# Regrouped loads, a last batch in two halves and new engine orders in an eight-core two-layer attention and experts kernel

## The chip, the cores and the metric

The kernel runs on 8 cores of one Trainium2 chip, four to a die. Each core takes 4 of 32 batch elements and nothing passes between cores. The time is that of the slowest core in device microseconds, the median of the runs shown.

## The reference, cut to what matters

`x` and `ctx` are 32 x 128 x 256 in fp32. Four residual blocks follow each other, called a, b, c and d with e in the kernel:

```
a: x = x + tanh(g0) * (decay_mask * (rot(ln(x) Wq) rot(ctx Wk)^T)) (ctx Wv)      # one retention head of 256
b: x = x + tanh(g1) * sum over the top 2 of 8 experts of share_e * (ln(x) We_e^T + be_e)
c: x = x + tanh(g2) * (attention of 16 heads of 16, queries from ln(x), keys from ctx, values ctx itself) Wc + bc
d/e: weights of q, k, v are mixed from the top 2 of 4 experts, chosen by a router on the mean token;
     x = x + tanh(g3) * (self-attention of 16 heads of 16 on ln(x)) Wo + bo
```

## The kernel before, in words

All constants and inputs lie in one array `data` of 128 partitions in DRAM and come into one tile `held` in SBUF. `LOADS` says which of them make one DMA; the Sync engine issues the DMAs in the order of its list in `SCHEDULE`, one semaphore for each. So `LOADS` sets what lands together, and the list in which order.

Everything else is a list too. `SCHEDULE` has one list of steps for each engine, and an entry such as `b_m2.1` is step `b_m2` for batch element 1 (there are four, 0 to 3). Each engine works off its list in order; a step begins with the waits for its inputs, so a step that waits holds all that is listed behind it. `BANK` gives each product of TensorE one of eight banks of PSUM; before it writes a bank, TensorE waits for the reader of the product that had the bank before it (`claim`). Tiles in SBUF are mostly double, by the parity of the batch element.

The steps, by stage:

- `idle`: two products of 128 columns from a zeroed tile, ahead of the first load.
- a: `a_k`, `a_q`, `a_v` project; `a_k` and `a_q` on VectorE multiply by the rotation tables and `a_ka`, `a_qa` add the two halves of the rotation (on VectorE or GpSimd); `a_st`, `a_ag` are the layer norm's statistics, `a_ve`, `a_rs` the root on GpSimd, `a_nm` the normalisation, `a_tr` its transposes; `a_r` the scores, `a_o` the output.
- b: the same norm and transposes; `b_g` and `b_g0` to `b_g4`, `b_e`, `b_w0` to `b_w2`, `b_w`, `b_be` are the gate; `b_m0` to `b_m3` the products with four pairs of experts. These run in fp32r in three passes, each operand split into a high and a low part: `we_hi` (ScalarE) and `we_lo` (VectorE or GpSimd) for the weights of a pair, `b_hi` and `b_lo` for x. `b_m0a` and `b_m0b` (VectorE) add the results into x.
- c: norm, `c_q`, `c_k`, scores `c_s` (four banks), score maxima `c_m0` to `c_m3`, `c_mh`, `c_ml`, `c_mt` (the maxima transposed), the scores again transposed with the maxima taken off (`c_ua`, `c_ub`, four banks), exponents `c_p0` to `c_p3` on ScalarE, `c_v` the values, `c_z0` to `c_z3` the division and turning, `c_o` the output.
- d: norm, router `d_h`, `d_lg`, mixing of the weights `d_c0` to `d_c2` (VectorE), projections `d_q`, `d_k`, `d_v`. e: as c, from those, with `e_b` for the bias of the last output.

Steps that exist in the code without being in the old lists: `e_p0a` to `e_p3b`, `e_va`, `e_vb`, `e_z0a` to `e_z3b`, `e_oa`, `e_ob`, which do the exponents, values, division and output for heads 0, 1 and 2, 3 of each group one after the other.

Of the kernel before, what the change touches and what calls it, by code (L numbers as in the profile page):

```python
# [24 lines left out]
E1 = 4  # L25
# [29 lines left out]
    "q1": [("wq1", KT * D)],  # L55
    "vp": [("vp0", H * BLK), ("vp1", H * BLK), ("vp2", H * BLK), ("vp3", H * BLK)],
    "c1": [("wc1", KT * D), ("wh", KT * P), ("wo", KT * D)],
    "mix": [("wx", E1 * 3 * KT * D)],
# [19 lines left out]
        b_e.1 b_hi.1 we_hi3.0 b_w.0 b_w.1 c_k.1 b_tr.2 b_tr.3 b_hi.2 b_e.2 b_e.3 b_w.2 c_tr.0 b_hi.3 c_k.2 c_q.0 b_w.3 c_tr.1 c_q.1
        c_mt.0 c_p0.0 c_p1.0 c_p2.0 c_p3.0 c_mt.1 c_tr.2 c_q.2 c_p0.1 c_p1.1 c_p2.1 c_p3.1 c_tr.3 c_k.3 c_q.3 c_mt.2 d_tr.0 c_p0.2
        c_p1.2 c_p2.2 c_p3.2 d_e.0 c_mt.3 c_p0.3 d_tr.1 c_p1.3 c_p2.3 c_p3.3 d_q.0 d_e.1 d_k.0 d_tr.2 d_k.1 d_q.1 d_v.0 d_v.1 d_e.2  # L80
        d_tr.3 e_mt.0 e_p0.0 e_p1.0 e_p2.0 e_p3.0 d_q.2 d_e.3 e_mt.1 d_k.2 e_p0.1 e_p1.1 e_p2.1 e_p3.1 d_q.3 d_k.3 d_v.2 e_mt.2
# [1193 lines left out]
```

## Time and profile before

| | |
|---|---|
| median of 3 runs | 128.07 us (127.97 to 128.86) |
| the profiled execution | 128.5 us, span of its slowest core 126.7 us |
| spans of the 8 cores | 125.5 to 126.7 us |
| busy on the slowest core: TensorE, VectorE, ScalarE, GpSimd | 116.5, 99.4, 56.1, 38.7 us |
| weight loads of TensorE | 97.2 us, beside the products |
| DMA | 10.89 MB, nearly all in the first 35 us |

The span runs from the first to the last instruction of a core. A share of busy time is an average over stages with different limits. In rows, PE is TensorE, PEld its weight loads, DVE VectorE, ACT ScalarE, POOL GpSimd and SP the Sync engine; SPq, DVEq are sequencers. A name as `a_kt` is a tile of the program and L950 a line of it.

### The profile page before, as it was taken

Reading aid. Unit: us, or ns where it says so; the run is one execution under the profiler, and the core shown is the slowest. Engines: PE = TensorE matmul, PEld = TensorE weight load, DVE = VectorE, ACT = ScalarE, POOL = GpSimd, SP = SyncE. Lnnn points to the kernel's source line nnn. Section 1 sums busy time; section 2 is a strip of 40 time slices with the busy share of each in tenths; the row PEclk is TensorE's granted clock in tenths of the full one; section 3 lists DMA queues with packets and bytes.
Section 4 is the critical chain, followed back from the end, with each engine's and each line's share of the span. In section 5 each row is a group of like instructions: output and inputs, shape, how many; then the busy total and the mean of one; then the engine's idle time right before and its main releaser. Section 6 shows DMA issues by size and latency. Waiting matters only on the chain.

```text
span 126.7 us, 3590 instructions; the slowest of 8 cores (125.5 to 126.7 us)
## 1 busy us (share of the span) xinstructions
PE 116.5 (92%) x1264; PEld 97.2 (77%) x1264; DVE 99.4 (78%) x321; ACT 56.1 (44%) x152; POOL 38.7 (31%) x77
## 2 busy tenths in 40 slices
...
GB/s 82 202 278 294 302 321 319 359 349 357 287 59 5 0 3 5 0 0 0 5 5 0 0 5 0 5 3 0 0 5 0 0 5 10 0 0 5 0 83 83
DMA packets 3185, 10.89 MB, mean 86 GB/s; under 512 B 352, under 2 KB 1120, under 8 KB 2912
## 3 DMA queue, kind: packets, MB, share of 16 engines
...
q8 instruction: 10, 0.16, 0.5%
...
## 4 chain that ended last, share of the span: by engine, by line
PE 65%; DVE 14%; issue 8%; DMA 7%; SPq 2%; DVEq 1%; POOL 1%; ACT 0%
PE bank L950 40%; PE bank L983 7%; DMA held<-data 7%; PE bank L993 6%; PE bank L1010 6%; DVE held L760 3%; PE bank L955 3%; PE bank L1000 2%; SPq L319 2%; PE bank L1123 1%; DVE held L606 1%; DVE b_wt L738 1%; DVE e_ty L788 1%; DVEq L301 1%; DVE e_smx L767 1%
## 5 line engine op out<-in xcount | busy, mean ns | idle before, releaser
L452 ACT ACTIVATE held<-bank 128x512 f32<-128x512 f32 x32 | 16.7, 607 | 11.0 <-PE bank L1000 10.8
L760 DVE SCALAR_TENSOR_TENSOR held<-bank,b_wt,held 128x256 f32<-128x256 f32 x32 | 15.3, 480 | 1.5 <-PE bank L950 0.2
L950 PE MATMUL bank<-held 128*128 128x128 f32 (+1 forms) x80 | 13.5, 315 | 1.5 <-DMA held<-data 1.5
L950 PEld LDWEIGHTS bank<-held 128*128 128x128 f32 x80 | 11.5, 204 | 2.2 <-DMA held<-data 1.8
L950 PE MATMUL bank<-we_h,b_th 128*128 128x512 f32 x32 | 11.6, 445 | 0.0
L950 PE MATMUL bank<-we_h,b_tl 128*128 128x512 f32 x32 | 10.2, 398 | 0.0
L767 DVE TENSOR_REDUCE c_smx<-bank 128x4 f32<-128x512 f32 x16 | 10.1, 680 | 0.1
L950 PE MATMUL bank<-we_l,b_th 128*128 128x512 f32 x32 | 10.1, 397 | 0.0
L767 DVE TENSOR_REDUCE e_smx<-bank 128x4 f32<-128x512 f32 x16 | 10.0, 679 | 0.1
L942 DVE SCALAR_TENSOR_TENSOR d_wx<-held,d_e 128x512 f32 x12 | 8.7, 741 | 1.8 <-issue 0.9
L950 PE MATMUL bank<-d_t,d_wx 128*128 128x128 f32 x64 | 8.9, 284 | 0.0
L417 POOL TENSOR_TENSOR e_zy<-e_ty,e_rz 128x128 f32<-128x128 f32 x4 | 1.5, 402 | 22.9 <-DVE e_rz L794 22.9
L950 PEld LDWEIGHTS bank<-d_t,d_wx 128*128 128x128 f32 x64 | 7.7, 192 | 0.4 <-issue 0.3
L370 POOL TENSOR_TENSOR c_rstd<-c_mv,held 128x1 f32<-128x1 f32 x4 | 0.8, 206 | 22.2 <-DVE c_mv L654 22.2
L950 PEld LDWEIGHTS bank<-we_h,b_tl 128*128 128x128 f32 x32 | 6.1, 192 | 1.4
L950 PEld LDWEIGHTS bank<-we_l,b_th 128*128 128x128 f32 x32 | 6.1, 190 | 1.5
L474 ACT ACTIVATE e_km<-bank,d_bx,d_sc 128x128 f32<-128x128 f32 x16 | 6.0, 456 | 2.0 <-PE bank L950 2.0
L647 DVE BATCH_NORM_STATS2 a_stats<-held 128x6 f32<-128x256 f32 x4 | 1.7, 427 | 6.2 <-DMA held<-data 6.2
L474 ACT ACTIVATE c_km<-bank,held 128x128 f32<-128x128 f32 x16 | 6.0, 468 | 0.5 <-PE bank L950 0.5
L950 PEld LDWEIGHTS bank<-we_h,b_th 128*128 128x128 f32 x32 | 5.4, 196 | 1.0 <-issue 0.4
L993 PE MATMUL bank<-e_qt,e_km 32*128 32x128 f32 x128 | 4.7, 282 | 1.6 <-ACT e_mxt L445 0.7
L950 PE MATMUL bank<-nothing 128*128 128x128 f32 x24 | 5.1, 408 | 1.0 <-DVE nothing L621 1.0
...
## 6 DMA issues: line engine op xcount, KB each, us to landing
...
held<-data SPq DMA_DIRECT2D x4, 512.0 KB, 11.7
held<-data SPq DMA_DIRECT2D x5, 256.0 KB, 9.1
held<-data SPq DMA_DIRECT2D x3, 384.0 KB, 8.7
...
```

The costliest lines, as they stand in the source:

```text
L319: sp.dma_start(held[:, at:end], data_in[:, at:end]).then_inc(sem[f"loaded_{name}"], 16)
L452: nc.scalar.activation(pt[s][g][:, :, :], tiles(psum(f"{s}_u{g}", t)), ACT.Exp).then_inc(sem[f"{s}_u.free"], 1)
L474: last = nc.scalar.activation(dst[:, m, odd], psum(step, t)[:, m * P:(m + 1) * P], ACT.Identity, bias=bk[:, odd, m:m + 1], scale=scale[:, ...
L760: nc.vector.scalar_tensor_tensor(stream[t], psum(s[:4], t)[:, i * D:(i + 1) * D], b_wt[now][:, e:e + 1], stream[t], ALU.mult, ALU.add).the ...
L767: nc.vector.tensor_reduce(mx[k][now][:, GH * g:GH * (g + 1)], tiles(psum(f"{k}_s{g}", t)), axis=AX.X, op=ALU.max, negate=True).then_inc(se ...
L942: nc.vector.scalar_tensor_tensor(d_wx[:, j], expert(chosen[t][1], j), d_e[now][:, 0:1], expert(chosen[t][0], j), ALU.mult, ALU.add).then_i ...
L950: return nc.tensor.matmul(dst, lhs, rhs, start=k == 0, stop=k == last)
L955: ins = nc.tensor.transpose(dst[:, m], part, ident)
L983: ins = nc.tensor.matmul(psum(f"{s}_s{g}", t)[:, m * D:(m + 1) * D], qt[s][t % TWO][rows(g), m], keys[rows(g), m].rearrange("p o k -> p (o ...
L993: nc.tensor.matmul(psum(f"{s}_u{g}", t)[:, j * P:(j + 1) * P], keys[rows(g), j // 2, j % 2], qt[s][t % TWO][rows(g), j // 2], start=j == 0 ...
L1000: ins = nc.tensor.matmul(psum(f"{s}_u{g}", t)[:, j * P:(j + 1) * P], sel[rows(g), j], mxt[s][rows(g), :], start=False, stop=j == GH - 1, t ...
L1010: ins = nc.tensor.matmul(psum(product, t)[rows(g), n * P:(n + 1) * P], values[:, h], pt[s][g][:, j], start=True, stop=True, tile_position= ...
```

## The change

Three things in the data, and new lists. The four contexts without `ctxt0` make one load (`ctx`), `x1` and `x2` another; `decay` goes with the query weights, `wq1` with the heads' copies of the context, `wc1`, `wh` and `wo` with the expert weights: 16 loads instead of 18, the contexts issued first. The last batch element's closing attention is listed in its halves. The low parts of pairs 1 and 3 (`we_lo1`, `we_lo3`) are on GpSimd instead of pair 0's, and two of the low parts of x (`b_lo.1`, `b_lo.2`); two of the divisions `c_z2` go to GpSimd, the normalisations `c_nm` and three of four `a_ka` to VectorE. Four idle steps stand ahead instead of six. All lists have new orders and all products new banks. The lists and `BANK` are cut here to what the text speaks of; no function changes.

```diff
 LOADS = {
     "ctx0": [("ctxt0", KT * P), ("wk0", KT * D)],
+    "ctx": [("ctxt1", KT * P), ("ctxt2", KT * P), ("ctxt3", KT * P)],
     "x0": [("x0", D), ("ident", P), ("eps", 2)],
-    "q": [("wq0", KT * D), ("turn_q", 2 * P)],
-    "x1": [("x1", D), ("ctxt1", KT * P), ("decay", P)],
+    "q": [("wq0", KT * D), ("turn_q", 2 * P), ("decay", P)],
+    "x1": [("x1", D), ("x2", D)],
+    "x3": [("x3", D)],
-    "x2": [("x2", D), ("ctxt2", KT * P)],
-    "x3": [("x3", D), ("ctxt3", KT * P)],
-    "q1": [("wq1", KT * D)],
-    "vp": [("vp0", H * BLK), ("vp1", H * BLK), ("vp2", H * BLK), ("vp3", H * BLK)],
-    "c1": [("wc1", KT * D), ("wh", KT * P), ("wo", KT * D)],
-    "mix": [("wx", E1 * 3 * KT * D)],
+    "vp": [("wq1", KT * D), ("vp0", H * BLK), ("vp1", H * BLK), ("vp2", H * BLK), ("vp3", H * BLK)],
+    "mix": [("wc1", KT * D), ("wh", KT * P), ("wo", KT * D), ("wx", E1 * 3 * KT * D)],
 pe, the start
-        idle.0 idle.1 idle.2 idle.3 idle.4 idle.5 a_k.0 a_tr.0 a_k.1 a_k.2 a_tr.1 a_q.0 a_q.1 a_k.3 a_r.0 a_v.0 a_v.1 a_r.1 a_tr.2
-        a_tr.3 a_o.0 a_o.1 a_q.2 a_v.2 a_v.3 a_q.3 c_k.0 b_tr.0 b_tr.1 c_k.1 b_g.0 b_g.1 c_k.2 a_r.2 a_r.3 b_m1.0 a_o.2 a_o.3 b_w.0
+        idle.0 idle.1 idle.2 idle.3 a_k.0 a_k.1 a_k.2 a_k.3 a_tr.0 a_v.0 a_v.1 a_tr.1 a_q.0 a_tr.2 a_q.1 a_q.2 a_v.2 a_v.3 a_r.0
+        a_r.1 a_tr.3 a_o.0 a_o.1 c_k.0 c_k.1 a_q.3 b_tr.0 b_tr.1 a_r.2 b_g.0 b_g.1 b_m2.0 b_m1.0 a_r.3 b_w.0 a_o.2 a_o.3 b_be.0
...
 pe, the end
-        d_v.1 d_tr.3 e_s.1 e_mt.0 e_ua.0 e_ub.0 d_h.3 d_k.2 d_q.2 d_lg.3 e_v.0 e_mt.1 e_ua.1 e_ub.1 d_q.3 e_s.2 d_k.3 d_v.2 e_v.1
-        e_s.3 e_mt.2 e_ua.2 e_ub.2 e_ua.3 e_mt.3 d_v.3 e_ub.3 e_v.2 e_o.0 e_o.1 e_v.3 e_o.2 e_b.3 e_o.3
+        d_tr.3 e_s.1 e_mt.0 d_h.3 e_ua.0 e_ub.0 d_lg.3 d_q.2 d_k.2 e_v.0 e_mt.1 e_ua.1 e_ub.1 e_s.2 d_q.3 d_k.3 d_v.2 e_v.1 e_mt.2
+        e_s.3 e_ua.2 e_ub.2 d_v.3 e_ua.3 e_mt.3 e_v.2 e_ub.3 e_o.0 e_o.1 e_va.3 e_vb.3 e_b.3 e_o.2 e_oa.3 e_ob.3
...
 act, the end
-        e_p0.2 e_p1.2 e_p2.2 e_mt.3 e_p3.2 e_yb.0 e_yb.1 d_v.3 e_p0.3 e_p1.3 e_p2.3 e_p3.3 e_yb.2
+        e_p0.2 e_p1.2 e_p2.2 e_p3.2 e_yb.0 e_yb.1 e_mt.3 d_v.3 e_p0a.3 e_p1a.3 e_p2a.3 e_p3a.3 e_p0b.3 e_p1b.3 e_p2b.3 e_p3b.3
+        e_yb.2
 dve, the start and the end
-        warm.0 a_st.0 a_ag.0 a_nm.0 a_st.1 a_ag.1 a_k.0 a_st.2 a_nm.1 a_ag.2 a_k.1 a_st.3 a_q.0 a_ag.3 a_qa.0 a_q.1 a_nm.2 a_qa.1
-        a_k.2 a_ka.2 a_r.0 a_r.1 a_k.3 a_o.0 a_o.1 b_st.0 b_st.1 a_q.2 b_ag.0 b_ag.1 we_lo1.0 b_nm.0 a_qa.2 b_nm.1 a_q.3 b_lo.0
+        warm.0 a_st.0 a_k.0 a_ag.0 a_st.1 a_nm.0 a_st.2 a_ag.1 a_ag.2 a_ka.0 a_nm.1 a_k.1 a_nm.2 a_st.3 a_ka.1 a_q.0 a_qa.0 a_q.1
+        a_ag.3 a_k.2 a_qa.1 we_lo0.0 a_r.0 a_r.1 a_q.2 a_o.0 a_o.1 b_st.0 b_st.1 b_ag.0 b_ag.1 a_qa.2 b_nm.0 b_nm.1 we_lo2.0 b_lo.0
...
-        e_m1.3 e_m2.3 e_m3.3 d_c2.3 e_mh.3 e_ml.3 e_z1.1 e_z3.0 e_z2.1 e_z3.1 e_z0.2 e_z1.2 e_z3.2 e_o.0 e_o.1 e_z0.3 e_z1.3 e_z2.3
-        e_z3.3 e_o.2 e_o.3
+        e_z3.0 e_m0.3 e_m1.3 e_m2.3 e_m3.3 e_mh.3 e_z1.1 e_ml.3 e_z2.1 e_z3.1 e_z0.2 e_z1.2 e_z3.2 e_o.0 e_o.1 e_z0a.3 e_z0b.3
+        e_z1a.3 e_z2a.3 e_z1b.3 e_z3a.3 e_z2b.3 e_z3b.3 e_o.2 e_o.3
 pool
-        a_ve.0 a_rs.0 a_ve.1 a_rs.1 a_ka.0 a_ka.1 fill.0 a_ve.2 a_ve.3 a_rs.2 a_rs.3 a_nm.3 we_lo0.0 a_ka.3 b_ve.0 b_ve.1 b_rs.0
-        b_rs.1 a_qa.3 b_ve.2 b_ve.3 b_rs.2 b_rs.3 select.0 c_ve.0 c_rs.0 c_ve.1 c_rs.1 c_nm.1 c_ve.2 c_rs.2 c_nm.2 c_xb.0
+        a_ve.0 a_rs.0 a_ve.1 a_ve.2 a_rs.1 a_rs.2 fill.0 a_ve.3 a_rs.3 a_nm.3 we_lo1.0 a_ka.2 b_ve.0 b_ve.1 b_rs.0 b_rs.1 a_qa.3
+        we_lo3.0 b_lo.1 b_ve.2 b_ve.3 b_rs.2 b_rs.3 b_lo.2 select.0 c_ve.0 c_rs.0 c_ve.1 c_rs.1 c_ve.2 c_rs.2 c_xb.0 c_ve.3 c_xb.1
+        c_rs.3 c_z2.0 d_xb.0 c_xb.2 d_ve.0 d_rs.0 c_xb.3 d_ve.1 d_rs.1 d_nm.1 d_ve.2 d_rs.2 d_nm.2 c_z2.3 d_ve.3 d_rs.3 d_nm.3
...
 sp
-        in_x0.0 in_ctx0.0 in_x1.0 in_turn.0 in_x2.0 in_q.0 in_x3.0 in_v.0 in_we0.0 in_we1.0 in_q1.0 in_we2.0 in_k1.0 in_vp.0
-        in_we3.0 in_rows.0 in_mix.0 in_c1.0 e_out.0 e_out.1 e_out.2 e_out.3
+        in_ctx0.0 in_ctx.0 in_x0.0 in_turn.0 in_x1.0 in_v.0 in_x3.0 in_q.0 in_we0.0 in_we1.0 in_k1.0 in_we2.0 in_rows.0 in_we3.0
+        in_vp.0 in_mix.0 e_out.0 e_out.1 e_out.2 e_out.3
 BANK
-    "e_mt": "5 4 5 3", "e_u": "6245 3570 3705 4612", "e_s": "4176 0137 4123 4612"
+    "e_mt": "2 0 3 3", "e_u": "1025 3257 2315 7624", "e_s": "1536 5437 1064 0764"
```

## Rows read from the trace of the kernel before

**Rows 1.** The page, busy time, share of the span and instructions of each engine.

```profile
PE 116.5 (92%) x1264; PEld 97.2 (77%) x1264; DVE 99.4 (78%) x321; ACT 56.1 (44%) x152; POOL 38.7 (31%) x77
```

**Rows 2.** Spans and mean granted clock by core, core 5.

```profile
core 5: 125.5 us, clock 0.992
```

**Rows 3.** Busy time by stage, core 1: stretch, then each engine's, granted clock, DMA share, GB/s.

```profile
12.00:30.00 18.00, 18.00 (x121) 17.12 (x121) 14.41 (x54) 8.73 (x21) 10.66 (x24) 0.87 1.02 329
30.00:45.00 15.00, 14.99 (x72) 12.13 (x71) 13.95 (x58) 3.77 (x12) 5.03 (x10) 0.97 0.32 116
45.00:78.00 33.00, 32.46 (x388) 25.44 (x386) 28.84 (x72) 14.27 (x41) 9.48 (x16) 1.00 0.01 2
78.00:110.00 32.00, 29.69 (x446) 24.91 (x449) 27.92 (x102) 20.42 (x60) 8.26 (x13) 1.00 0.01 3
```

**Rows 4.** Chain that ended last: start, us, what; its first and sixth load.

```profile
0.73 0.38 SPq L319
...
3.04 8.68 DMA held<-data
```

**Rows 5.** DMA issues: count, KB, us from issue to landing; x0, ctx0, x2.

```profile
held<-data SPq DMA_DIRECT2D x1, 193.0 KB, 2.7
...
held<-data SPq DMA_DIRECT2D x1, 384.0 KB, 5.3
...
held<-data SPq DMA_DIRECT2D x1, 256.0 KB, 7.3
```

**Rows 6.** TensorE's timeline, core 1: start, us, work, count, idle before and its releaser.

```profile
1.04 5.14 PE L950 MATMUL bank<-nothing 128*128 128x128 f32 x24 [1.04 <-DVE nothing L621]
...
11.77 2.05 PE L950 MATMUL bank<-a_t,held 128*128 128x128 f32 x16 [0.48 <-DMA held<-data]
...
28.73 0.80 PE L950 MATMUL bank<-we_h,b_th 128*128 128x512 f32 x2
...
45.95 0.41 PE L955 MATMUL bank<-held,c_xn 128*128 128x128 f32 x2 [0.34 <-DVE c_xn L661]
```

**Rows 7.** TensorE's timeline, core 5.

```profile
11.15 2.05 PE L950 MATMUL bank<-a_t,held 128*128 128x128 f32 x16 [0.22 <-DMA held<-data]
...
27.49 0.71 PE L950 MATMUL bank<-we_h,b_th 128*128 128x512 f32 x2
...
44.69 0.41 PE L955 MATMUL bank<-held,c_xn 128*128 128x128 f32 x2 [0.34 <-DVE c_xn L661]
```

**Rows 8.** VectorE's timeline, core 1, 15 to 22 us.

```profile
15.09 0.40 DVE L661 TENSOR_SCALAR a_xn<-held,a_mv,a_rstd 128x256 f32<-128x256 f32 x1
15.41 0.28 DVE L675 TENSOR_TENSOR a_qt<-a_qtab 128x128 f32<-128x128 f32 x1
...
20.00 0.76 DVE L614 TENSOR_TENSOR a_qtab<-bank,held 128x256 f32<-128x256 f32 x2
...
20.82 1.19 DVE L637 TENSOR_TENSOR we_l<-held,we_h 128x1024 fp32r<-128x1024 f32 x1
```

**Rows 9.** GpSimd's timeline, core 1, 15 to 23 us.

```profile
15.67 1.32 POOL L381 TENSOR_SCALAR a_xn<-held,a_mv,a_rstd 128x256 f32<-128x256 f32 x1 [0.43 <-POOL a_rstd L374]
17.48 2.37 POOL L364 TENSOR_TENSOR we_l<-held,we_h 128x1024 fp32r<-128x1024 f32 x1 [0.48 <-ACT we_h L445]
...
20.98 1.22 POOL L370 TENSOR_TENSOR b_rstd<-b_mv,held 128x1 f32<-128x1 f32 x2 [0.30 <-DVE b_mv L654]
```

**Rows 10.** TensorE's timeline, core 1, holes after 78 us.

```profile
82.08 0.41 PE L955 MATMUL bank<-held,d_xn 128*128 128x128 f32 x2 [0.45 <-POOL d_xn L381]
...
97.41 1.12 PE L993 MATMUL bank<-e_qt,e_km 32*128 32x128 f32 x29 [0.67 <-ACT e_mxt L445]
...
111.64 1.12 PE L993 MATMUL bank<-e_qt,e_km 32*128 32x128 f32 x29 [0.67 <-DVE e_smx L767]
...
119.66 1.08 PE L1010 MATMUL bank<-held,e_vp 128*32 128x128 f32 x32 [0.37 <-issue]
...
122.86 1.13 PE L950 MATMUL bank<-held,e_yt 128*128 128x256 f32 x4 [0.20 <-DVE e_yt L816]
```

More of the change, by code:

```diff
@@ new lines @@
+        a_r.1 a_tr.3 a_o.0 a_o.1 c_k.0 c_k.1 a_q.3 b_tr.0 b_tr.1 a_r.2 b_g.0 b_g.1 b_m2.0 b_m1.0 a_r.3 b_w.0 a_o.2 a_o.3 b_be.0
+        b_m0.0 b_m3.0 b_w.1 b_m0.1 b_be.1 b_tr.2 b_tr.3 b_m1.1 b_g.2 b_g.3 b_m2.1 b_m3.1 b_m1.2 b_m0.2 b_w.2 b_w.3 b_m2.2 c_tr.0
+        b_be.2 b_be.3 c_tr.1 c_q.0 c_q.1 c_s.0 b_m3.2 c_s.1 b_m0.3 c_mt.0 b_m1.3 c_ua.0 c_ub.0 c_k.2 b_m2.3 c_tr.2 c_mt.1 b_m3.3
+        c_q.2 c_v.0 c_ua.1 c_ub.1 c_s.2 c_tr.3 c_k.3 c_v.1 c_q.3 c_o.0 c_mt.2 c_s.3 c_ua.2 c_ub.2 c_o.1 d_tr.0 c_v.2 d_h.0 c_ua.3
@@ L78 @@
[L78 to L81, printed above, removed]
@@ L82 @@
-        e_p0.2 e_p1.2 e_p2.2 e_mt.3 e_p3.2 e_yb.0 e_yb.1 d_v.3 e_p0.3 e_p1.3 e_p2.3 e_p3.3 e_yb.2
+        a_tr.0 a_v.0 a_tr.1 a_tr.2 we_hi0.0 a_v.1 a_v.2 gates.0 we_hi1.0 we_hi2.0 a_tr.3 b_tr.0 b_tr.1 b_hi.0 a_v.3 b_hi.1 b_e.0
+        b_e.1 we_hi3.0 b_w.0 c_k.0 b_w.1 c_k.1 b_tr.2 b_tr.3 b_hi.2 b_hi.3 b_e.2 b_e.3 b_w.2 b_w.3 c_tr.0 c_tr.1 c_q.0 c_q.1 c_mt.0
+        c_p0.0 c_p1.0 c_p2.0 c_k.2 c_p3.0 c_mt.1 c_tr.2 c_q.2 c_p0.1 c_p1.1 c_p2.1 c_p3.1 c_tr.3 c_k.3 c_q.3 c_mt.2 c_p0.2 c_p1.2
+        c_p2.2 c_p3.2 d_tr.0 c_mt.3 d_tr.1 d_e.0 c_p0.3 c_p1.3 c_p2.3 c_p3.3 d_e.1 d_tr.2 d_k.0 d_q.0 d_k.1 d_q.1 d_v.0 d_v.1 d_tr.3
```

36 lines of the change are left out of this document (16 added, 20 removed), and 12 rows, old and new, of the table BANK.

## The prediction, made before the changed kernel was run

> **What bounds the kernel now.** I read the page's busy shares first, then spans and clocks by core, then busy time by stage, then the chain of waits, and last the engines' timelines at each hole of TensorE.
>
> TensorE is busy 92% of the span and VectorE 78%; ScalarE and GpSimd have room [rows 1]. The stage table shows where TensorE is not busy: never from 12 to 45 us, 0.5 us in 45 to 78 and 2.3 us in 78 to 110 [rows 3]. VectorE is at 13.95 of 15 us in 30 to 45 and 27.92 of 32 in 78 to 110, so it is the co-bound of both. The chain of waits says the same: loads until 11.7 us [rows 4], TensorE from there, VectorE between 29 and 46 us, then mostly TensorE. The granted clock on core 1 is 0.87 of the upper level, 2.4 GHz, in 12 to 30 us; core 5 has a span of 125.5 us, 1.2 less than core 1, at a mean clock of 0.992 [rows 2, 3].
>
> The change alters hardly any of TensorE's work, so the time can move in four places only: the start, the gate stage (20 to 45 us), the holes after 78 us, and the tail. The profiled execution took 128.5 us, 1.8 us more than its span and 0.4 above the median of 128.07; I add up differences and take them off the median.
>
> **1. The start.** Landing times are issue plus time to landing. SyncE issues a load every 0.46 us (the first at 0.73, the sixth at 3.04 [rows 4]). With the bytes ahead of each load and in it: 193 KB landed at 3.4 us, 577 at 6.5, 1326 at 9.9 and 1710 (the query weights) at 11.7 [rows 4, 5]. Placed on that curve by their cumulative bytes, the new loads land so (estimates): ctx0 (384 KB) 4.9 us, the other three contexts (768) 7.3, x0 (961) 8.2, turn (1134) 9.0, x1 with x2 (1390) 10.2, wv0 (1646) 11.4, wq0 (2222) 13.1, when the value weights, with the same bytes ahead, landed before. In the new order TensorE runs its four idle steps to 4.5 us (24 matmuls took 5.14 us, 16 take 3.4 [rows 6]), waits 0.4 us, has the four key projections done by 10.4 us (1.0 us for eight matmuls, as the query projections took [rows 6]), and then waits for x0 through VectorE: statistics at 8.2; the key rotation (0.76 us [rows 8]) that now stands ahead of the aggregation holds it until turn's landing plus 0.7; normalised x at 11.3. The value projections then cover the wait for wq0: the first query projection starts at about 13.6 us, against 11.8 before. By then four key and two value projections are done (2.9 us more of work than before at 11.8, when three key ones were), so the start is worth 2.9 - 1.8 = 1.1 us. VectorE now takes three of the four key rotations' second steps, two more than before, 0.4 us each (two instructions of 0.28 that overlap [rows 8]).
>
> **2. From there to the first expert matmul.** VectorE is the limit here. From 12.8 us its new list, at the spacings of the old one (rotation 0.67 us, second step 0.40, normalise 0.32, low part 1.12, residual 0.43), runs without a hole to the statistics of the first two batches, 22.1 us. GpSimd now does the low part of pair 1 ahead of its second step and the b statistics: 2.37 us [rows 9], from 19.6 to 22.0, then 0.9, then four short instructions of 1.1. Queued behind it are the reciprocal roots of the first two batches, and VectorE, TensorE's transposes and all expert steps wait for them: normalised x at 24.0 instead of 22.8 us. Then two normalisations, the low part of pair 2 (1.19 us [rows 8]) and the first low part of x: the first expert matmul at 26.4 us. Before it was at 28.73 on core 1 and 27.49 on core 5 [rows 6, 7], with one key projection and one retention product more behind it (1.45 us at full clock, 1.75 at the granted one), so at equal work 27.0 and 26.05. Core 1, whose start was the later one, gains 0.6 us; core 5, whose loads land earlier (query projections from 11.15 us against 11.77 [rows 6, 7]), would be at 26.0 and gains nothing: of the 1.1 us of the start about half stays on the slowest core. The two ends: -0.7 (all of the early order's gain on the slow cores) and +1.0 (next paragraph). I take -0.2.
>
> The +1.0 is a wait between VectorE and GpSimd. At 20.98 us two additions of one element per partition took GpSimd 1.22 us, where GpSimd's short instructions beside it take a fifth of that; they ended just after VectorE's 1.19 us low part of 20.82 [rows 8, 9]. In the new order VectorE's low part of pair 0 (17.8 to 18.9 us) meets GpSimd's last normalisation of stage a, 1.32 us [rows 9], which would end 1.0 us later, and with it the last transposes, the low part of pair 1 and the b statistics. The Trainium skill ("SBUF — State Buffer", Who interferes with whom) has it that a VectorE instruction with two inputs in SBUF and a GpSimd instruction exclude each other: the later one waits for the whole of the first; the trace agrees with its 1.22 us. By that rule step 2 would come to +0.4 us on core 1 and +1.0 on core 5; it speaks against moving low parts to GpSimd.
>
> **3. Gate and expert stage, to 45 us.** VectorE loses one low part of weights (1.1 us), two of x (0.67) and the scaling of two bias rows (0.65, moved to near 70 us), and gains 0.8 of second steps; net 1.6 us less in the stage where it ran 93% [rows 3]. TensorE had only small holes there: none on core 1 until a 0.34 us wait at 45.95 us for the c normalisation [rows 3, 6]. So -0.3 us, between -0.5 and, if the low part of pair 3 on GpSimd (2.4 us, due about 33 us) is late for its expert step, +1.0. The three c normalisations that return to VectorE (0.40 us each, 0.32 from start to start [rows 8]) fall where VectorE has 4 us of idle time (28.84 of 33 busy [rows 3]); without that cover they cost 1.0 us.
>
> **4. The holes after 78 us.** The holes of 0.2 us and more, each told on its row of TensorE's timeline, are ten: 0.30, 0.45, 0.29, 0.20, 0.28, 0.67, 0.67, 0.25, 0.37, 0.20, sum 3.68 (five of the ten: [rows 10]). What the new order does to them: the 0.45 (transposes waiting for GpSimd's normalisation) goes, as statistics now follow the residual at once; of the 0.67 at 97.41 us (the shift matrix and the next scores share bank 5 before, and also bank 2 after) 0.3 is filled by a router product put between; the 0.67 at 111.64 goes, since the transpose now stands a whole score step ahead; the 0.25 (second scores after the score maxima) goes, since the values' projection is put ahead of them. That is 1.67. VectorE, 87% busy [rows 3], cannot follow all of it, and two reciprocal products now go through GpSimd, slower and with two hand-overs, one of them queued behind a normalisation there of some 1.3 us [rows 9], and the last c output waits for it. I take half, -0.8; ends -1.7 and +0.8.
>
> **5. The tail.** Eight activations of half size replace four, so the first half of the values product can start before the last exponent, and VectorE's closing steps run on one half while TensorE works on the other. Yet between 117.4 us, when the last shift and the product before last are done, and 124.0, the end of the last output, TensorE has two outputs, the last values, output 2, the bias and output 3 to run: 6.6 us with holes of 0.37 and 0.20 [rows 10], 6.05 us of work. What is late next is TensorE itself, so only its holes go: at most -0.57, least 0 (a late second half); I take -0.4.
>
> **Sum:** -0.2 - 0.3 - 0.8 - 0.4 = -1.7 us. Each step was worked with unit times and no waits that I did not see, and a new order of 300 VectorE steps brings some: each hole of the old order is about 0.3 us, and I allow two, +0.6. Forecast -1.1 us: about 127.0 us.
>
> **Rivals.** (a) *The late holes close too and VectorE follows*: step 4 at -1.7, step 2 at -0.7, no new holes: -3.1, about 125.0 to 125.9 us. For it: 2.3 us of holes in 78 to 110, some plainly from banks. Against: VectorE's 87%. (b) *The gains move rather than add*: the front is VectorE's anyway, half of step 5 stays, holes reappear: -0.2, about 127.9. For it: TensorE is busy 92% and VectorE co-bound at both ends. (c) *Slower, GpSimd as the new gate*: low parts of 2.4 us stand ahead of the b statistics and collide with VectorE as in the 1.22 us row [rows 9]; step 2 at +1.0, step 3 at +1.0, since pair 3 is late and the product banks stay full, steps 4 and 5 at -0.4 together: +1.6, about 129.7. It decides if the normalised x of batch 0 comes after 25.2 us. (d) *The split does nothing*, as TensorE's queue of outputs hides it: forecast plus 0.4, 127.4, inside the forecast's own range.
>
> **How the numbers follow.** Forecast with (d), 126.3 to 127.6: 0.42. (b), to 128.5: 0.20. (a): 0.22. (c): 0.16. About 1% (1.28 us) is what a measurement of this kernel can tell from no change. Faster by over 1% needs 126.8 or less: all of (a) and 0.18 of the forecast's 0.42, together 0.40. Slower (over 129.35): 0.12, of (c). Same: 0.48. The range leaves out the best part of (a) and the worst of (c): 125.3 to 129.3. The likeliest time is 127.0.
>
> **What would show it.** Right: the first query projection near 13.6 us with eight key and value steps ahead; the first expert matmul at 26 to 27 us; no 0.67 us hole near 110 us; the last output's matmul follows output 2 without a hole. Wrong: contexts landing after 8 us; GpSimd's last a normalisation ending after 20 us (then (c)); TensorE idle over 0.5 us in 20 to 35 us; c outputs waiting for GpSimd's product; holes over 3 us after 78 us. A deeper or longer fall of the clock would hide the gain: core 1, at 0.87 in 12 to 30 us, took 34.2 us from the first query projection to the first c transposes, core 5 33.5 [rows 3, 6, 7].

## The result, and the profile after

The changed kernel is slower, by about 2%. It takes 131.18 us (median of 4 runs, 130.33 to 132.31) and the kernel before 128.37 us beside it (4 runs, 127.97 to 128.86); the ratio is 1.0205, 95% interval 1.017 to 1.024. (Ratios, here and below, leave out slow executions: those with a whole die longer at a lower clock, and those over 1.5% above the same kernel's fastest.) I had forecast 127.0 us and a range that ended at 129.3. The profiled execution took 132.3 us. On its slowest core TensorE is busy as long as before, 116.9 us against 116.5 [rows 1], but in a span 3.8 us longer:

```profile
PE 116.9 (90%) x1256; PEld 97.0 (74%) x1256; DVE 100.9 (77%) x324; ACT 56.2 (43%) x156; POOL 38.8 (30%) x77
```

Spans and mean granted clock by core:

```profile
core 0: 127.1 us, clock 0.994
core 1: 130.5 us, clock 0.968
...
core 3: 128.2 us, clock 0.980
...
core 5: 128.9 us, clock 0.965
```

Two things are to be seen. Even the shortest cores have 127 us, where before the longest had 126.7. And three cores are 1.1 to 3.4 us longer than core 0. So two losses stack up: one on all cores, one on some. I read the first on core 0, which has only the first. TensorE's timeline there (start, us, work, count, idle before and its releaser):

```profile
4.50 1.06 PE L949 MATMUL bank<-held 128*128 128x128 f32 x8
6.45 2.94 PE L949 MATMUL bank<-held 128*128 128x128 f32 x24 [0.90 <-DMA held<-data]
10.86 0.41 PE L954 MATMUL bank<-held,a_xn 128*128 128x128 f32 x2 [1.47 <-DVE a_xn L660]
...
13.06 1.06 PE L949 MATMUL bank<-a_t,held 128*128 128x128 f32 x8
...
20.43 0.46 PE L954 MATMUL bank<-held,a_xn 128*128 128x128 f32 x2 [1.31 <-POOL a_xn L380]
...
27.17 0.70 PE L949 MATMUL bank<-we_h,b_th 128*128 128x512 f32 x2
...
31.43 0.30 PE L1073 MATMUL bank<-held,b_wt 128*128 128x128 f32 x1 [0.79 <-DVE b_wt L737]
...
33.89 0.67 PE L949 MATMUL bank<-a_v,a_ret 128*128 128x256 f32 x2 [1.66 <-DVE a_ret L682]
```

(Lines stand one lower than before: L949 is L950 there.) The start is as forecast, with the query projection at 13.06 us. Then come holes that the kernel before did not have: 1.31 us ahead of the last a transposes, 0.79 ahead of the gate weights, 1.66 ahead of an a output. What VectorE and GpSimd do at the first and the last of them:

```profile
17.97 1.22 DVE L636 TENSOR_TENSOR we_l<-held,we_h 128x1024 fp32r<-128x1024 f32 x1
...
30.43 0.16 DVE L723 TENSOR_TENSOR b_s<-b_e 128x1 f32<-128x1 f32 x1
...
31.20 2.31 DVE L723 TENSOR_TENSOR b_s<-b_e 128x1 f32<-128x1 f32 x1
33.43 0.15 DVE L724 TENSOR_TENSOR b_we<-b_e,b_mask 128x8 f32<-128x8 f32 x1
33.51 0.28 DVE L682 TENSOR_TENSOR a_ret<-bank,held 128x128 f32<-128x128 f32 x1
```

```profile
18.02 2.27 POOL L380 TENSOR_SCALAR a_xn<-held,a_mv,a_rstd 128x256 f32<-128x256 f32 x1
20.26 2.35 POOL L363 TENSOR_TENSOR we_l<-held,we_h 128x1024 fp32r<-128x1024 f32 x1
...
31.14 2.36 POOL L363 TENSOR_TENSOR we_l<-held,we_h 128x1024 fp32r<-128x1024 f32 x1 [2.45 <-ACT we_h L444]
```

The first collision: VectorE's low part begins at 17.97 us, GpSimd's normalisation 0.05 later, and takes 2.27 us where before it took 1.32 [rows 9]. The second goes the other way. GpSimd's low part of pair 3 begins at 31.14 us, and VectorE's addition of one number per partition, 0.06 us behind it, lasts 2.31 us: until GpSimd is done. The same addition for batch 0 took 0.16. The decay product behind it waits, and TensorE for that.

The second loss is in the granted clock. Core 1, and core 0 for comparison (stretch, then TensorE's, its loads', VectorE's, ScalarE's and GpSimd's busy time, granted clock, DMA share, GB/s):

```profile
core 1 of [0, 1, 2, 3, 4, 5, 6, 7], span 130.5 us
30.00:45.00 15.00, 12.56 (x48) 9.78 (x46) 11.73 (x39) 5.83 (x16) 4.99 (x7) 0.77 0.31 108
...
78.00:110.00 32.00, 29.01 (x452) 24.30 (x455) 27.89 (x101) 18.11 (x57) 10.13 (x16) 1.00 0.01 2
...
32.00:34.00 2.00, 0.80 (x3) 0.42 (x3) 2.00 (x1) 1.56 (x5) 2.00 (x1) 0.96 1.01 342
34.00:36.00 2.00, 1.45 (x4) 1.21 (x5) 1.06 (x5) 0.11 (x1) 0.84 (x2) 0.50 0.25 104
36.00:38.00 2.00, 2.00 (x6) 1.62 (x5) 1.58 (x7) 0.00 (x0) 0.19 (x1) 0.50 0.00 0
38.00:40.00 2.00, 2.00 (x6) 1.52 (x6) 0.77 (x2) 0.00 (x0) 0.00 (x0) 0.50 0.00 0
...
core 0 of [0, 1, 2, 3, 4, 5, 6, 7], span 127.1 us
32.00:34.00 2.00, 0.34 (x3) 0.14 (x2) 2.00 (x4) 1.45 (x5) 2.00 (x2) 1.00 1.04 356
34.00:36.00 2.00, 2.00 (x10) 1.68 (x11) 1.58 (x7) 0.00 (x0) 0.22 (x2) 1.00 0.26 104
36.00:38.00 2.00, 2.00 (x11) 1.58 (x10) 1.91 (x6) 0.06 (x1) 0.55 (x3) 1.00 0.00 0
```

The stage of 30 to 45 us, in which TensorE was busy 14.99 of 15 us at 0.97 [rows 3], now has 12.56 at 0.77; the stage after 78 us has 29.01 of 32 where it had 29.69. Behind the two holes core 1 is granted 0.50, the lower level (1.2 GHz), for over 6 us. From 36 to 38 us it is as busy as core 0 and does 6 matmuls, core 0 does 11. Cores 3 and 5 fell too; cores 0, 2, 4, 6 and 7, whose holes there were as long (1.5 to 1.7 us), did not. In the profiled execution of the kernel before no core was ever at 0.50; the 0.81 seen there on all cores at some time between 16 and 33 us is seen after, too.

### The profile page after: what moved, and what is told of

It is laid out like the page before. It is cut to its first block, busy times and chain, and to the rows that moved or that the text cites. A ratio compares the mean times of both kernels' runs of the same rounds, so it can differ in the third digit from the quotient of the medians.

```text
span 130.5 us, 3582 instructions; the slowest of 8 cores (126.9 to 130.5 us)
## 1 busy us (share of the span) xinstructions
PE 116.9 (90%) x1256; PEld 97.0 (74%) x1256; DVE 100.9 (77%) x324; ACT 56.2 (43%) x156; POOL 38.8 (30%) x77
## 4 chain that ended last, share of the span: by engine, by line
PE 65%; DVE 11%; issue 8%; POOL 5%; DMA 5%; ACT 1%; SPq 1%; DVEq 1%; POOLq 0%; ACTq 0%
PE bank L949 40%; PE bank L982 7%; PE bank L1009 6%; PE bank L992 6%; DMA held<-data 5%; PE bank L954 3%; PE bank L999 2%; DVE b_s L723 2%; POOL a_xn L380 2%; POOL a_rstd L373 1%; DVE a_ktab L613 1%; DVE c_smx L766 1%; SPq L318 1%; PE bank L1122 1%; DVE held L605 1%
## 5 line engine op out<-in xcount | busy, mean ns | idle before, releaser
L451 ACT ACTIVATE held<-bank 128x512 f32<-128x512 f32 x28 | 14.7, 602 | 11.8 <-PE bank L999 11.8
L949 PE MATMUL bank<-held 128*128 128x128 f32 (+1 forms) x80 | 12.9, 317 | 0.0
L949 PE MATMUL bank<-we_h,b_th 128*128 128x512 f32 x32 | 12.1, 463 | 0.0
L949 PEld LDWEIGHTS bank<-held 128*128 128x128 f32 x80 | 11.5, 208 | 0.8
L949 PE MATMUL bank<-we_h,b_tl 128*128 128x512 f32 x32 | 10.9, 424 | 0.0
L766 DVE TENSOR_REDUCE e_smx<-bank 128x4 f32<-128x512 f32 x16 | 10.2, 682 | 0.6 <-PE bank L982 0.6
L949 PE MATMUL bank<-we_l,b_th 128*128 128x512 f32 x32 | 10.5, 410 | 0.0
L766 DVE TENSOR_REDUCE c_smx<-bank 128x4 f32<-128x512 f32 x16 | 10.2, 679 | 0.3 <-PE bank L982 0.3
L949 PE MATMUL bank<-d_t,d_wx 128*128 128x128 f32 x64 | 8.5, 281 | 0.4 <-DVE d_wx L941 0.4
L949 PEld LDWEIGHTS bank<-d_t,d_wx 128*128 128x128 f32 x64 | 7.7, 192 | 1.3 <-issue 0.8
L949 PEld LDWEIGHTS bank<-we_h,b_tl 128*128 128x128 f32 x32 | 6.6, 206 | 1.6
L949 PEld LDWEIGHTS bank<-we_l,b_th 128*128 128x128 f32 x32 | 6.5, 202 | 1.7
L444 ACT ACTIVATE a_t<-bank 128x256 f32<-128x256 f32 x4 | 1.5, 384 | 12.9 <-PE bank L954 12.9
L949 PEld LDWEIGHTS bank<-we_h,b_th 128*128 128x128 f32 x32 | 5.8, 207 | 1.7 <-issue 0.7
## 6 DMA issues: line engine op xcount, KB each, us to landing
out<-e_out SPq DMA_DIRECT2D x4, 128.0 KB, 1.8
```

The source lines that it names most:

```text
L451: nc.scalar.activation(pt[s][g][:, :, :], tiles(psum(f"{s}_u{g}", t)), ACT.Exp).then_inc(sem[f"{s}_u.free"], 1)
L766: nc.vector.tensor_reduce(mx[k][now][:, GH * g:GH * (g + 1)], tiles(psum(f"{k}_s{g}", t)), axis=AX.X, op=ALU.max, negate=True).then_inc(se ...
L949: return nc.tensor.matmul(dst, lhs, rhs, start=k == 0, stop=k == last)
```

## The experiments

All kernels were timed beside the kernel before, mostly at 127.1 to 127.4 us on the chips used. I name the theories: **A**, a VectorE instruction with two inputs in SBUF and a GpSimd instruction wait for each other, and where they meet lies the loss on all cores; **C**, TensorE's hole behind it lets the granted clock fall, and that is the loss on some.

**The changed kernel once more.**

> The changed kernel as it is, for a comparison on the same chip. All theories: 2% slower than before; cores whose granted clock never falls to 0.50 near 127.1 us of span, some cores at 0.50 for 3 to 6 us from about 34 us on, and these 1.3 to 3.4 us longer.

130.46 us (130.32 to 131.82, 4 runs), ratio 1.0283 (1.0222 to 1.0345). Six cores have 127.1 to 127.5 us, the two that fell to 0.50 behind the second collision 128.5. Core 1 fell between 27 and 28 us, behind the first hole (1.32 us, to 20.35 us) and one of 0.57 us at 24.87, and still has 127.3: it was back before the second hole, which swallowed its lateness.

**The gate step late.** VectorE's `b_w0.1`, which holds the addition, goes behind four steps that have a bank or one input:

```diff
-b_w0.1 a_r.3 a_o.2 a_o.3 b_st.2 b_st.3 b_w1.1
+a_r.3 a_o.2 a_o.3 b_st.2 b_st.3 b_w0.1 b_w1.1
```

> One VectorE step moved: the two small gate products of batch 1 (two inputs in SBUF) stand behind the residuals and statistics of batches 2 and 3 instead of ahead of the last decay product; GpSimd's low part of pair 3 stays. Theory A (a VectorE instruction with both inputs in SBUF cannot run while GpSimd's low part runs; one with an input in PSUM, or one input, can): the 2.31 us addition is back at 0.16 us, TensorE's hole of 1.66 us ahead of the last output of stage a falls under 0.4, undisturbed spans fall by 1.5 us to about 125.6. Theory B (the stretched addition is the DMA traffic's, or a hidden wait for the exponents): whatever VectorE does beside the low part is slow, the hole stays above 1.2 us and spans stay above 126.8. Theory C (the fall of TensorE's clock to 0.50 follows from the holes at 31 to 34 us): no core goes to 0.50, and the slowest core is within 1 us of the others; without C, some cores still go to 0.50. Time by A and C 0.995 to 1.005 of before.

127.92 us (127.71 to 128.47, 7 runs), ratio 1.0055 (1.003 to 1.0079). VectorE:

```profile
30.74 0.28 DVE L682 TENSOR_TENSOR a_ret<-bank,held 128x128 f32<-128x128 f32 x1
...
33.40 0.37 DVE L723 TENSOR_TENSOR b_s<-b_e 128x1 f32<-128x1 f32 x1
```

GpSimd's low part runs from 30.68 for 2.38 us here as well. Beside it the decay product, one of whose inputs lies in a bank, takes its usual 0.28. One moved step gives 2.5 us back, and no core falls in the profiled execution. In three of the seven executions one core still had a mean clock of 0.986 or 0.987, so a rare fall is left without the second collision.

**The statistics early.** `a_ag.3` directly behind `a_st.3` on VectorE, so that GpSimd normalises before VectorE's low part begins:

```diff
-a_st.3 a_ka.1 a_q.0 a_qa.0 a_q.1 a_ag.3
+a_st.3 a_ag.3 a_ka.1 a_q.0 a_qa.0 a_q.1
```

> One VectorE step moved: the aggregation of batch 3's statistics in stage a stands directly behind its statistics, four steps earlier, so that GpSimd's normalisation of batch 3 is done before VectorE's low part of pair 0 starts. Theory A: that normalisation takes 1.3 us instead of 2.27, TensorE's hole of 1.3 us at 20 us falls under 0.3, everything up to the first expert product comes 0.8 to 1.0 us earlier; the end gains less, 0.3 to 1.0 us, as the hole at 34 us is tied to ScalarE's and GpSimd's pair 3. Rival (VectorE's own list bounds the stage, the normalisation is hidden): the hole moves to another step and spans change by under 0.2 us. The falls to 0.50 stay.

129.88 us (129.31 to 130.55, 4 runs), ratio 1.0206 (1.014 to 1.0272). The normalisation:

```profile
15.73 1.43 POOL L380 TENSOR_SCALAR a_xn<-held,a_mv,a_rstd 128x256 f32<-128x256 f32 x1
```

The 1.31 us hole is gone and cores that do not fall have 126.0 us instead of 127.3. But the second collision stands (2.31 us), and five of eight cores fall behind it.

**Both moves.**

> Both moves. Theory A with C: undisturbed spans 124.7 us, no core at 0.50, time 0.985 to 0.997 of before, that is what the forecast had without the two collisions (127.0 us). If the two gains do not add (VectorE's list is next), 1.00 of before.

126.97 us (126.62 to 128.37, 10 runs), ratio 1.0003 (0.9966 to 1.004). The two collisions and what follows them are the whole 3% that the rerun lost, and without them the change is worth nothing. Three of the ten executions, at 128.0 to 128.4 us, had one core at 0.986 or 0.987. The first c transposes start at 46.5 to 47.6 us instead of 49.4 to 49.8, still behind 43.6 to 44.7 with the old front (the kernel with the split alone, below); both kernels list other work ahead of them, so only their ends compare.

**Pair 3 back on VectorE.**

```diff
 pool
-we_lo3.0 b_lo.1
+b_lo.1
 dve
-b_st.3 b_w1.1
+b_st.3 we_lo3.0 b_w1.1
```

> The changed kernel with one part undone: the low part of pair 3 back on VectorE, behind b_st.3, and not on GpSimd; b_w0.1 stays where it was, ahead of a_r.3. Theory A (VectorE's addition b_s waits for GpSimd's two-input product in flight, not for anything in VectorE's own list): b_s takes 0.16 us again, the 1.65 us hole goes, no core's granted clock falls to 0.50 after 32 us; the first collision (a_xn 2.27 us, hole of 1.31) stays and with it a rare fall near 28 us; VectorE has 1.2 us more in a stage where it is nearly full, so 128.0 to 128.8 us. Rival (the place of b_w0.1 in the order is at fault, whatever GpSimd does): a VectorE step near 31 us stays at 2 us or more and the time at 130.

128.77 us (128.66 to 128.86, 4 runs), ratio 1.0121 (1.0103 to 1.0139). `b_w0.1` stands where the change put it:

```profile
31.14 0.15 DVE L723 TENSOR_TENSOR b_s<-b_e 128x1 f32<-128x1 f32 x1
...
33.71 1.21 DVE L636 TENSOR_TENSOR we_l<-held,we_h 128x1024 fp32r<-128x1024 f32 x1
```

So it is GpSimd's instruction that held VectorE, not VectorE's own order. Theory A holds in both directions: GpSimd's low part held VectorE here, and VectorE's low part held GpSimd's normalisation at the first collision. VectorE pays 1.2 us for the low part, and TensorE then waits 0.62 us for it.

**A collision put into the kernel before.** It had the same low part on GpSimd, 2.37 us long, and lost nothing, since VectorE had only steps with an input in a bank or a single input beside it (core 1, [rows 9] has GpSimd's at 17.48 us):

```profile
16.60 0.29 DVE L675 TENSOR_TENSOR a_kt<-a_ktab 128x128 f32<-128x128 f32 x1
16.80 0.28 DVE L676 TENSOR_TENSOR a_kt<-a_ktab 128x128 f32<-128x128 f32 x1
...
17.58 0.74 DVE L614 TENSOR_TENSOR a_ktab<-bank,held 128x256 f32<-128x256 f32 x2
18.48 0.93 DVE L606 SCALAR_TENSOR_TENSOR held<-bank,tg,held 128x256 f32<-128x256 f32 x2 [0.16 <-PE bank L950]
19.33 0.74 DVE L647 BATCH_NORM_STATS2 b_stats<-held 128x6 f32<-128x256 f32 x2
```

The first two lines are instructions with both inputs in SBUF too, and they run inside GpSimd's normalisation of 15.67 to 16.99 us [rows 9], which reads one tensor and one number per partition: they took their usual time. So theory A is shown for GpSimd's two-input low part, and for a normalisation that starts behind VectorE's low part, and not for every such pair.

Two decay products moved ahead bring a two-input instruction into the low part's time:

```diff
-a_k.2 a_ka.2 a_r.0 a_r.1 a_k.3
+a_r.0 a_r.1 a_k.2 a_ka.2 a_k.3
```

> The kernel before with VectorE's two decay products a_r.0 and a_r.1 listed ahead of the key rotation a_k.2, a_ka.2 instead of behind it. Nothing is added. It puts the two additions of a_ka.2 (both inputs in SBUF, 0.28 us each) into the 2.37 us in which GpSimd computes the low part of pair 0, where the kernel before has only VectorE steps with an input in a bank or with one input. Theory A: the first addition starts near 18 us and lasts until GpSimd is done near 19.9, 1.5 to 2 us; the residuals of a, the b statistics and TensorE behind them come 1 to 1.5 us later, so 128.0 to 128.7 us where before takes 127.3, and on some cores the granted clock may fall after TensorE's hole. Rival (an order of its own is free, blocking is particular to the gate's one-element steps or to the changed kernel): 0.28 us each, time within 0.3 us of before.

133.06 us (132.78 to 133.92, 4 runs), ratio 1.0485 (1.0431 to 1.0538): the largest loss of the study, from an edit that adds no work. VectorE, GpSimd and TensorE on core 0:

```profile
16.39 0.29 DVE L683 TENSOR_TENSOR a_ret<-bank,held 128x128 f32<-128x128 f32 x1 [1.25 <-PE bank L950]
...
17.38 1.63 DVE L675 TENSOR_TENSOR a_kt<-a_ktab 128x128 f32<-128x128 f32 x1
18.93 0.28 DVE L676 TENSOR_TENSOR a_kt<-a_ktab 128x128 f32<-128x128 f32 x1
```

```profile
16.49 2.37 POOL L364 TENSOR_TENSOR we_l<-held,we_h 128x1024 fp32r<-128x1024 f32 x1 [0.46 <-ACT we_h L445]
```

```profile
24.73 0.41 PE L955 MATMUL bank<-held,b_xn 128*128 128x128 f32 x2 [2.23 <-DVE b_xn L661]
```

The first half of the rotation's second step, `a_ka.2`, lasts from 17.38 to 19.01, while GpSimd ends at 18.86. That is 1.35 us over its 0.28. The move has a second price that has nothing to do with GpSimd: ahead of the second decay product VectorE waits 1.25 us for TensorE, a wait that the key rotation filled in the old order. Together they are the 2.6 us by which the first normalised x of stage b is late (24.18 us, against 21.56 on core 0 of the kernel with the split alone, whose front is the old one). So the collision is shown, and is about half of the lateness; the hole behind both is 2.23 us. Then four of eight cores fall, although all eight have that hole. They have 129.7 to 131.0 us, the others 126.9 to 128.3. I had put 1 to 1.5 us on it: the collision was right, VectorE's own wait was not foreseen, and the fall had been a "may".

**Idle products in the hole.** The decisive pair for theory C: the same kernel with 16 products from the zeroed tile where TensorE stood still.

```diff
-c_k.0 b_tr.0
+c_k.0 idle.6 idle.7 idle.8 idle.9 b_tr.0
```

> The kernel before with the same two decay products moved as in the dose run (133.06 us, four of eight cores at a granted clock of 0.50 for 6 to 10 us), and four more idle steps (16 products of 128 columns, 2.1 us at the upper clock) in TensorE's list ahead of the first b transposes, where the dose run has its 2.23 us hole. The collisions and the lateness of the b statistics stay; only TensorE is busy meanwhile. Theory C (the fall comes from TensorE standing still): no core shows 0.50, all eight spans are those of the dose run's undisturbed cores, 126.9 to 127.7 us, and the time is 128.7 to 129.6. Rival (the fall comes with the collision or the late loads themselves): half of the cores fall again and the time is above 131.

130.02 us (129.82 to 130.12, 4 runs), ratio 1.0213 (1.018 to 1.0245). Core 0 without and with them:

```profile
25.00:27.00 2.00, 1.68 (x10) 1.57 (x9) 1.10 (x4) 1.22 (x4) 0.87 (x2) 0.53 0.91 294
27.00:29.00 2.00, 2.00 (x12) 2.00 (x11) 0.47 (x2) 2.00 (x5) 0.00 (x0) 0.50 1.12 406
```

```profile
25.00:27.00 2.00, 1.62 (x16) 1.64 (x16) 1.35 (x4) 1.55 (x4) 0.87 (x2) 1.00 1.06 321
27.00:29.00 2.00, 2.00 (x20) 2.00 (x20) 1.75 (x6) 1.86 (x5) 0.00 (x0) 1.00 1.06 356
```

20 matmuls instead of 12 in the same 2 us. No core has a mean clock under 0.996 in any of the four executions, all spans are 127.1 to 128.2 us, and useless work makes the kernel 3 us faster. The collision, VectorE's own wait and their lateness are still there, at 2.1%. It ended 0.4 us above my upper bound, as two holes of 0.35 and 0.38 us stay behind the filler. That the falls behind this hole come from TensorE standing still is shown here; why one core falls and its neighbour with the same hole does not stays open, and so does the cause of the rare falls (see the last run).

**The same in the changed kernel.** Three idle steps where it has its 1.66 us hole:

```diff
-a_o.2 a_o.3
+a_o.2 idle.4 idle.5 idle.6 a_o.3
```

> The changed kernel with both collisions left in, and three more idle steps (12 products of 128 columns, 1.6 us at the upper clock) in TensorE's list between the outputs of batches 2 and 3 of stage a, where it has its 1.65 us hole; nothing else. Theory C (the fall of the granted clock to 0.50 comes from TensorE's holes behind the two collisions): the hole closes, no core shows 0.50 after 30 us, all cores end within about 0.4 us of 127.2 us, and the time is 128.6 to 129.2 us against 130.5 of the unchanged list. Rival (the fall comes from something else, such as the chip's load at the end of the transfers): cores with a mean clock of 0.985 stay, and the time stays at 130 us or more. The holes' own price stays in either case, so neither theory has the kernel reach the 127.2 us of before.

129.3 to 130.9 us, ratio 1.0201 (1.0151 to 1.0251), against 1.0283 without. The hole closed to 0.19 and no core fell behind it, but core 7 fell in the same profiled execution, between the two places:

```profile
28.00:30.00 2.00, 2.00 (x6) 1.62 (x5) 1.96 (x15) 0.31 (x1) 0.88 (x2) 0.50 0.94 301
```

By this run alone theory C was half shown: I had said all cores at about 127.2 us and no low one, and there were low ones in three of the four executions compared. The intervals of the two ratios overlap as well.

**The split alone**, put into the kernel before (its last batch element in halves, as in the change):

```diff
-e_v.3 e_o.2 e_b.3 e_o.3
+e_va.3 e_vb.3 e_b.3 e_o.2 e_oa.3 e_ob.3
```

> The kernel before with one part of the change alone: the last batch element's closing exponents, values product and divisions listed in their two halves, with two banks for the values, and its output in two halves. My step 5: TensorE's holes of 0.37 and 0.20 us go, -0.4 us, at most -0.57: 126.7 to 126.9 us where before takes 127.2. Rival (d) of the prediction, TensorE's queue of outputs hides the split anyway: 0, within 0.1 us. A second rival, the eight half-size activations cost ScalarE more than four and make the second half late: +0.2 or more.

126.8 us (126.28 to 127.05, 8 runs), ratio 0.9956 (0.9939 to 0.9973): -0.56 us, the most that step 5 allowed. TensorE runs from the last values to the last output without a hole, where there were 0.37 and 0.20 [rows 10]:

```profile
117.16 1.38 PE L1011 MATMUL bank<-held,e_vp 128*32 128x128 f32 x32
118.47 1.13 PE L951 MATMUL bank<-held,d_bx 128*128 128x256 f32 x4
119.43 1.03 PE L951 MATMUL bank<-held,e_yb 128*128 128x256 f32 x4
120.30 1.09 PE L951 MATMUL bank<-held,e_yt 128*128 128x256 f32 x4
```

**Three moves against the late holes**, on top of both repairs:

```diff
 dve
-d_st.0 c_m0.3 d_ag.0 c_m1.3 c_z3.1 c_m2.3 c_m3.3 d_nm.0
+d_st.0 c_z3.1 c_m0.3 d_ag.0 c_m1.3 d_nm.0 c_m2.3 c_m3.3
 pe
-d_tr.2 d_h.2 c_o.3
+d_tr.2 c_o.3 d_h.2
```

> The changed kernel without both collisions (as in the two repairs together, 126.97 us), and three more steps moved, each to fill one of its late holes: the division c_z3.1 behind the statistics d_st.0 on VectorE, the normalisation d_nm.0 ahead of a score maximum instead of behind two, and the router product d_h.2 behind c_o.3 on TensorE. Theory (step 4: the late holes are order, VectorE can follow): the holes of 0.49, 0.39 and 0.8 us after 74 us shrink by 1.0 to 1.6 us in sum, and the time is 125.4 to 126.0 us, ratio 0.987 to 0.992. Rival (VectorE is the co-bound there, so a closed hole comes back at the next step): same sum of holes after 74 us, within 0.3 us of 126.97.

126.8 us, ratio 0.9957 (0.9942 to 0.9971). The median is 0.17 us under that with both repairs, the intervals overlap, and the ratio there carries three executions with a fallen core. The rival came: on core 0 the holes of 0.15 us and more after 74 us sum to 3.0 us, where both repairs had 3.2. Three waits closed or shrank and two others took their place:

```profile
76.70 1.08 PE L1009 MATMUL bank<-held 128*32 128x128 f32 x32 [0.73 <-ACT held L451]
...
88.45 1.10 PE L949 MATMUL bank<-held,c_yt 128*128 128x256 f32 x4 [0.80 <-DVE c_yt L815]
```

**The same with one idle step** ahead of `b_w.0`:

> As the kernel with three moves, and one idle step (4 products of 128 columns, 0.5 us) in TensorE's list behind the last retention product a_r.3, where a 0.79 us hole waits for the gate's weights. Theory C: the one core with a mean clock of 0.986 that 3 of 10 runs of the repaired kernel had is gone, and the highest times with it: the range of the runs narrows below 1 us and the median is that of the kernel with three moves or 0.1 to 0.3 us less. Rival (the filler delays what is behind it): +0.1 to +0.3 us, and the rare low core stays.

126.76 us, ratio 0.9978 (0.9945 to 1.0011). The hole there fell from 0.79 to 0.24 us, but one of the five executions compared still had a core at 0.986 and 127.9 us. It tells nothing for or against.

**Real work in the holes.** On top of the three moves, TensorE's `a_r.2` goes ahead of `b_tr.0` and `a_o.2` ahead of `b_w.0`, and `c_z2.3` from GpSimd to VectorE:

```diff
 pe
-b_tr.0 b_tr.1 a_r.2
+a_r.2 b_tr.0 b_tr.1
-b_w.0 a_o.2
+a_o.2 b_w.0
```

> The kernel with both repairs and three moves, and three more edits that each put real work or nothing into one of its remaining holes: TensorE's scores a_r.2 ahead of the transposes b_tr.0 (a 0.48 us hole there at 24.1 us, the scores take 0.45), its output a_o.2 ahead of the transpose b_w.0 (a 0.78 us hole at 30.5 us, the output takes 0.45), and the division c_z2.3 on VectorE (0.48 us for two) instead of GpSimd, where it waits behind a normalisation of 1.2 us and TensorE waits 0.80 us at 88.4 us. If the holes are order alone: -0.45 -0.45 -0.5, so 125.4 to 125.8 us, ratio 0.985 to 0.989. Rival (VectorE is co-bound, the holes come back behind it): 126.5 to 126.8, ratio 0.995. The highest clock fall chance is as in the repaired kernel.

125.79 us, ratio 0.9883 (0.9862 to 0.9904): the first kernel over 1% better than before. One of its four executions is not in that ratio: core 6 had a mean clock of 0.973 there, and it took 128.0 us. The gain came from the front: the first hole closed, the second fell to 0.36 us. The division moved to VectorE gave nothing, since its transpose stood behind five small steps, and the hole of 0.80 became 1.06.

**The transpose ahead of those steps.**

```diff
-c_z2.3 d_w2.0 d_w0.1 d_i.1 d_w1.1 d_b1.0 c_z3.3
+c_z2.3 c_z3.3 d_w2.0 d_w0.1 d_i.1 d_w1.1 d_b1.0
```

> The best kernel so far (125.79 us) with VectorE's transpose c_z3.3 directly behind the division c_z2.3, ahead of eight small router steps of batches 0 and 1. In that kernel TensorE's hole ahead of the last c output was still 1.06 us, since the transpose (0.44 us) waited for the small steps and not for the division: the move of the division alone gave nothing there. Expected: the hole falls to 0.3 us or less, the next mixed weights hold the next projection where they did less the 0.44, so -0.3 to -0.6 us, 125.2 to 125.5, ratio 0.984 to 0.987. Rival (ScalarE's key masks, which wait for the small steps, become the wait): 125.8.

Ratio 0.9896 (0.9866 to 0.9926), the executions compared 125.8 to 126.2 us: no gain. The 1.06 us hole is gone, but on core 0 four smaller waits stand in its place, 0.19, 0.19, 0.28 and 0.19 us, the last for ScalarE's queries. Behind them comes a wait of 0.62 us for the score maxima that is the same in both kernels, and the product behind it starts at 95.79 us in both. So the rival, a later wait, came.

The profiled execution, with 128.3 us outside the ratio, has the lowest clock on core 2. It is at 0.50 from 12 to 14.5 us, behind a hole of 1.98 us at the start, and then once more:

```profile
28.00:29.00 1.00, 1.00 (x5) 0.84 (x4) 1.00 (x6) 0.00 (x0) 0.72 (x2) 0.80 1.15 365
29.00:30.00 1.00, 1.00 (x4) 0.72 (x4) 0.96 (x9) 0.25 (x1) 0.15 (x1) 0.50 1.00 327
```

From 12 to 28 us TensorE had stood still there for 0.44 us in all, in no hole of the size of those above. So theory C does not explain every fall: those behind the 2.23 us hole went when it was filled, and this one had no such hole ahead of it. With the new front a fallen core is rare without the collisions, but it is there (three of the ten executions with both repairs, one core each); what came before those falls is not known. Of 48 executions of the kernel before that were timed with these runs, none with a whole die at a lower clock among them, one had such a core; of the eight with the split alone, none.

## Why the prediction was wrong

**Step 1, the start: right.** The query projection came at 13.06 us (13.6). Counted as TensorE's busy time to 17.5 us less the idle steps, the mean over the eight cores is 10.9 us in the rerun and 10.2 with the old front (the kernel with the split alone): 0.7 us of the 1.1.

**Step 2 failed by the end that I did not take.** I had written the collision down, with place, partner and +1.0 us, and took -0.2, an average of gain and loss. The normalisation took 2.27 us, ended at 20.29, and the first expert matmul started at 27.1 us in the rerun against 26.0 without the collision: +1.0 us, as priced. The Trainium skill ("SBUF — State Buffer", Who interferes with whom) calls the ports that VectorE and GpSimd share an exclusive lock: whoever issues first has them for the whole instruction, and the other blocks. By that rule the normalisation, 0.05 us late, had to wait for the whole low part, and the trace agrees: 2.27 us. It does not agree everywhere: the instructions at 16.60 and 16.80 us in the kernel before lie inside a normalisation of GpSimd's and took 0.29 and 0.28 us, and there the measurement decides.

**Step 3 failed outright**, and this is the step that made the forecast miss. I took -0.3 and bounded it by +1.0 for a late pair 3, that is, by its reader on TensorE. Its low part was in time. What it did was to hold VectorE: 2.31 us for a step of 0.16, a hole of 1.66 in TensorE, 1.6 us on every core (first c transposes at 49.5 us in the rerun, 46.9 with both repairs, less the 1.0 of the first collision). I had applied the rule in one direction and at one place, and let the other two-input steps pass: I asked who waits for the 2.4 us instruction, and not which VectorE instructions lie beside it. The trace of the kernel before had the answer: 2.37 us on GpSimd [rows 9] cost nothing there, because of what stood beside it.

**The fall of the clock was in no step.** It stood at the end as a warning, in words, without a price. In the profiled executions it costs the cores that fall behind the second collision 1.1 to 3.4 us, and every one of the eight executions of the changed kernel has such a core, so the time always paid. The Trainium skill ("TensorE: Matmul & The Clock Gate", Part 1) has it that TensorE's clock passes at half rate unless activity keeps it up. The trace agrees with its 0.50, and the filler run with its cause for the falls behind the long hole. The fall at 29 us in the last run, on a TensorE that had hardly stood still, is not explained.

**Step 4 was too large.** Holes of 0.19 us and more from 75 us to the tail sum to 3.2 us on core 0 after, and to 3.0 before: nothing was gained, and I had taken -0.8. The 0.67 at 111 us is gone, as said; the 0.25 behind it stayed (0.24), and the 0.67 at 97 us only shrank to 0.52. The wait for the router's input (0.81 us) and those for the mixed weights and a normalisation (0.39 each) brought as much, as rival (b) had it.

**Step 5 was right**, and of the size of its upper end: -0.56.

**The allowance** of 0.6 us for unseen waits was about right: TensorE stands still for 0.9 us between 17.5 and 45 us with the old front (in the kernel with the split alone), for 1.8 with the new front and both repairs, for 4.5 in the changed kernel. So 0.9 us are ordinary waits of the new order, 2.7 are the two collisions. On a core that does not fall, with start, ordinary waits, collisions, step 4 and step 5 in this order: -0.7 + 0.9 + 2.7 + 0.0 - 0.6 = +2.3; measured in the rerun, spans of 127.3 us against about 125.1. Add 1.2 for a fall, and it is the 3.2 us of the rerun, within 0.3.

**The rival** that came nearest was (c), at 0.16: GpSimd as the gate, collisions as in the 1.22 us row, 129.7 us. It had the right engines, and one of its signs (the normalisation ending after 20 us). Its deciding point, the normalised x after 25.2 us, did not occur, but closely: it came at 24.4 us on core 0 and at 25.06 on core 1, the slowest. Its +1.0 for step 3 was to come from a late pair 3, which was in time. So its total came nearest by luck: most of the loss had a reason that it did not name.
